# Ternary weights rounded on ScalarE, H moved from one DMA queue, earlier first-weight loads, and the output bias added on VectorE

## What was changed

- The two comparisons of a weight piece become one VectorE clip to the range of plus and minus the scale, in place, and two ScalarE activations: one multiplies by the inverse scale and adds the rounding constant, the next subtracts it and writes FP8. The temporary TM goes away.
- The sums of ternary pieces move from GpSimd to VectorE, each made one step later; GpSimd keeps the loads and stores.
- Both blocks' H moves are issued by SyncE, and the second quantisation follows the take of A12 instead of that of S2.
- In the last tile SyncE issues the bias and f1q's groups before the stores, or between them and the loads of XA; the turns of the quantised x of the last three tiles come later, in the second stage.
- `skip_b` moves from GpSimd to VectorE, after the sums and before the takes.

```diff
-    TERN = {t: (2, 6, 9, 14, 15, 17, 18) for t in range(NT)}
+    TERN = {t: (2, 6, 9, 10, 12, 14, 15, 17, 18) for t in range(NT)}
...
 # sync_prog
+            if t == NT - 1:
+                load_b1()
+                load_f1(0, 5)
             for b in range(2):
                 store_xq(t - 1, b)
-            if t > 1:
-                for b in range(2):
-                    turn_xq(t - 2, b)
             if t == NT - 1:
-
+                for g in range(1, 5):
+                    load_f1(g, 9)
                 q.wait_ge(v_z, 2 * NT)
                 for i in range(3):
                     load_xa(i)
...
+                for g in range(5, 8):
+                    load_f1(g, 13)
+            elif t > 1:
+                for b in range(2):
+                    turn_xq(t - 2, b)
...
-        load_ab(e, q, 0)
+        load_ab(0)
         load_xa(3)
         for b in range(2):
             store_xo(NT - 1, b)
-        for b in range(2):
-            turn_xq(NT - 2, b)
+        load_ab(1)
         for b in range(2):
             store_xq(NT - 1, b)
         for b in range(2):
             q.wait_ge(d_xo[2 + b], 16 * (NT // 2))
         for b in range(2):
-            turn_xq(NT - 1, b)
+            q.wait_ge(d_xq[b], 16 * NT)
...
-                load_ab(e, q, i)
+                load_ab(i)
+                load_ab(i + 1)
+            if p <= 3:
+                for b in range(2):
+                    turn_xq(NT - 4 + p, b)
...
 # pool_prog: step_2 loads and stores; its four tensor_tensor sums are gone, and skip_b is gone
-            for j in range(i - 2, i):
-                skip_b(j)
...
 # act_prog
+        def convert(t, n):
...
+                    q.wait_ge(v_cl, i + 1)
+                    q.wait_ge(g_set, 5)
+                    e.activation(out=w[:], in_=w[:], func=AF.Identity, bias=MAGICS[:, 0:1],
+                                 scale=INV[:, wi:wi + 1]).then_inc(a_tm, 1)
...
+                    e.activation(out=RB[j], in_=w[:], func=AF.Identity, bias=MAGICS[:, 1:2],
+                                 scale=1.0, saturate=False).then_inc(a_tb, 1)
...
+                if fs - 1 in TERN[t]:
+                    convert(t, 1)
...
-            if i % 2:
-                load_ab(e, q, i)
...
 # dve_prog, step(i)
+            if i:
+                sums_2(i - 1)
...
-            e.tensor_scalar(out=TM[:], in0=w[:], scalar1=TH[:, 0, wi:wi + 1], scalar2=None,
-                            op0=ALU.is_gt, saturate=False).then_inc(v_tm, 1)
...
-            e.scalar_tensor_tensor(out=RB[j], in0=w[:], scalar=TH[:, 1, wi:wi + 1], in1=TM[:],
-                                   op0=ALU.is_lt, op1=ALU.subtract, reverse1=True,
-                                   saturate=False).then_inc(v_tn, 1)
+            e.tensor_scalar(out=w[:], in0=w[:], scalar1=SW[:, wi:wi + 1], scalar2=NEGSW[:, wi:wi + 1],
+                            op0=ALU.min, op1=ALU.max).then_inc(v_cl, 1)
...
+            for j in range(i - 2, i):
+                skip_b(j)
             for P in dn_order(p - 1):
                 take(p - 1, P)
-                if i < NB and P in (A11, S2):
-                    quant_h(i + (P == S2))
+                if i < NB and P in (A11, A12):
+                    quant_h(i + (P == A12))
```

More of the change, by code:

```diff
@@ L145, in build @@
     TO = [sbA(s1, "TO%d" % i, [128, 512], FP8) for i in range(2)]
-    TM = sbA(s1, "TM", [128, 512], FP8)
     SM = sbA(s1, "SM", [128, 112], F32)
@@ L155, in build @@
     SUM2 = small(2)
-    TH = small(4).rearrange("p (a b) -> p a b", a=2)
+    INV = small(2)
+    NEGSW = small(2)
+    MAGICS = small(2)
     LLS = small(2)
@@ L240, in build @@
     v_q = sem("v_q")
-    v_tm = sem("v_tm")
-    v_tn = sem("v_tn")
-    g_tt = sem("g_tt")
+    v_cl = sem("v_cl")
+    v_tt = sem("v_tt")
+    a_tm = sem("a_tm")
+    a_tb = sem("a_tb")
     v_qr = sem("v_qr")
@@ L265, in build @@
     a_h, a_hsq = sem("a_h"), sem("a_hsq")
-    g_sc, g_c, g_xb = sem("g_sc"), sem("g_c"), sem("g_xb")
+    g_sc, g_c, v_xb = sem("g_sc"), sem("g_c"), sem("v_xb")
     NG = NF
@@ L273, in build @@
     P2_FIRST = min(P2)
-    TERN = {t: (2, 6, 9, 14, 15, 17, 18) for t in range(NT)}
-    TERN[P2_FIRST] = (9, 14, 15, 17)
+    TERN = {t: (2, 6, 9, 10, 12, 14, 15, 17, 18) for t in range(NT)}
+    TERN[P2_FIRST] = (9, 10, 12, 14, 15, 17)
     TERN[NT - 1] = (2, 4, 6, 8, 9)
@@ L350, in moved @@
         return d_ab[i // 2 % 2][i % 2], 256 * (i // 4 + 1)
[L353 to L363, removed]
     def sync_prog(e):
@@ L400, in load_xa, with load_b1, load_f1 @@
                                 "w c a n -> w (c a n)")).then_inc(d_xa[i % 3], 16)
+        def load_b1():
+            q.wait_ge(p_val, NG * (NT - 1) + 5)
+            e.dma_start(out=B1T[:], in_=brow(b1d, F2)).then_inc(d_b1, 16)
+        def load_f1(g, fs):
+            q.wait_ge(p_val, NG * (NT - 1) + fs)
+            for i in range(4):
+                q.wait_ge(d_ts[i], F1_STORED[i])
+            part = f1h[g].rearrange("a r t -> (a r) t")
+            for k in range(4):
+                e.dma_start(out=f1q[32 * k:32 * (k + 1), g].rearrange("p (c e) t -> p c (e t)", e=2),
+                            in_=part[256 * k:256 * (k + 1)].rearrange(
+                                "(c w e) t -> w c (e t)", c=4, e=2)).then_inc(d_f1[g], 16)
         for b in range(2):
@@ L449, in load_xo, with load_ab @@
             e.dma_start(out=XO[i % 4][:], in_=rows(xoh, i)).then_inc(d_x2[i % 4], 16)
+        def load_ab(i):
+            p, b = divmod(i, 2)
+            q.wait_ge(v_hs, i + 1)
+            if p >= 2:
+                q.wait_ge(p_dn, 7 * (p - 1))
+            dst = AB[p % 2][b][:].rearrange("p h c t e -> p (h c) (t e)")
+            src = H[b][:].rearrange("p (k c n) -> p k c n", k=4, n=64)
+            for a in range(4):
+                for k in range(4):
+                    e.dma_start(out=dst[32 * k:32 * (k + 1), :, 64 * a:64 * (a + 1)],
+                                in_=src[32 * a:32 * (a + 1), k]).then_inc(d_ab[p % 2][b], 16)
         def store_out(i):
@@ L454, in store_out @@
             e.dma_start(out=rows(out, i), in_=XO[i % 4][:]).then_inc(d_out[i % 4], 16)
-        q.wait_ge(v_tn, NPC)
+        q.wait_ge(a_tb, NPC)
         e.dma_start(out=B2T[:], in_=brow(b2d, D)).then_inc(d_b2, 16)
-        load_ab(e, q, 0)
+        load_ab(0)
         load_xa(3)
@@ L560, in load_2 @@
             else:
-                q.wait_ge(v_tn, i - NTQ + 1)
+                q.wait_ge(a_tb, i - NTQ + 1)
             e.dma_start(out=TQ[i % NTQ][:], in_=piece(FT[PIECES[i][0]], i)).then_inc(
@@ L565, in store_b, with store_t, store @@
         def store_b(i):
+            q.wait_ge(a_tb, i + 1)
             e.dma_start(out=weight_part(i), in_=RB[i % 4]).then_inc(d_ts[i % 4], 16)
-        def sum_2(quad, W, a, b):
-            if quad or W in (T3, T4):
-                q.wait_ge(g_tt, SUM_AT(quad, W))
+        def store_t(quad, W):
+            q.wait_ge(v_tt, SUM_AT(quad, W) + 1)
             n = RB_OF[W]
[L572 to L580, removed]
             e.dma_start(out=sum_part(quad, W), in_=RB[n]).then_inc(d_ts[n], 16)
         def step_2(i):
-            q.wait_ge(v_tn, i + 1)
-            if i + NTQ < NPC:
-                load_2(i + NTQ)
+            if NTQ <= i + 2 < NPC:
+                load_2(i + 2)
+            if i:
+                store(i - 1)
+        def store(i):
             if i < NF1P:
@@ L592, in step_2 @@
                 store_b(i)
[L593 to L599, removed]
+            for W in ((), (T1,), (T2, T3), (T4,))[n]:
+                store_t(quad, W)
         e.memset(NEGH[:], -0.5).then_inc(g_set, 1)
@@ L603, in pool_prog @@
         e.memset(NEG1[:], -1.0).then_inc(g_set, 1)
+        e.memset(MAGICS[:, 0:1], MAGIC).then_inc(g_set, 1)
+        e.memset(MAGICS[:, 1:2], -MAGIC).then_inc(g_set, 1)
         e.dma_start(out=IDB[:], in_=identd).then_inc(d_id, 16)
@@ L665, in pool_prog @@
                     pieces(t, 1)
+                if last and fs == 10:
+                    store(NPC - 1)
             if not last:
+                pieces(t, 2)
+                stats_e(t, 0)
                 pieces(t, 3)
-                stats_e(t, 0)
-                pieces(t, 4)
         def scale_in(i):
@@ L700, in chain @@
                             scalar2=1.0 / 127.0, op0=ALU.mult, op1=ALU.mult).then_inc(g_c, 1)
[L702 to L705, removed]
         def load_f2(n):
@@ L813, in abs_pieces @@
                     nxt[0] += 1
+        def convert(t, n):
+            for _ in range(n):
+                if t in P2 and done[0] < P2[t].stop:
+                    i = done[0]
+                    w, j = TQ[i % NTQ], i % 4
+                    wi = PIECES[i][0]
+                    q.wait_ge(v_cl, i + 1)
+                    q.wait_ge(g_set, 5)
+                    e.activation(out=w[:], in_=w[:], func=AF.Identity, bias=MAGICS[:, 0:1],
+                                 scale=INV[:, wi:wi + 1]).then_inc(a_tm, 1)
+                    q.wait_ge(a_tm, i + 1)
+                    if i >= 4:
```

(58 more changed lines are left out.)

## What the kernel has to compute

```python
x = x + attn(layernorm(x))     # rmsnorm, x@B, scan h = lam*h + bu, h@C, rmsnorm, silu(z@w1)*(z@w3) @ w2
# then, for x of 4096 rows a core:
def act_quant(x):
    scale = 127.0 / clip(max(abs(x), axis=-1), 1e-5)
    return clip(round(x * scale), -128, 127) / scale
def weight_quant(w):
    scale = 1.0 / clip(mean(abs(w)), 1e-5)
    return clip(round(w * scale), -1, 1) / scale          # ternary
def bitlinear(x, w, b):
    return act_quant(rmsnorm(x)) @ weight_quant(w).T + b
h = gelu(bitlinear(layernorm(x), w1, b1))                 # 1024 -> 4096
x = x + bitlinear(h, w2, b2)                              # 4096 -> 1024
```

## Where the time went without the edit

| | before |
|---|---|
| time, median of 3 | 2118.26 us |
| time of the profiled execution | 2123.91 us |
| its span, slowest core | 2122.4 us |
| spans of the 8 cores | 2101.2 to 2122.4 us |
| TensorE busy, granted clock on that core | 1900.3 us (90%), 0.961 |
| VectorE / ScalarE / GpSimd busy | 1444.6 / 715.7 / 678.4 us |
| chain that ended last, largest shares | PE 34%, DVE 18%, ACTq 12%, issue 12%, POOL 9% |

### One profiled run, no edit

One profiled execution on the slowest core, in us unless ns is written; L12 is line 12 of the kernel. 1 busy time (PEld: TensorE's weight loads), 2 busy tenths in 40 slices (PEclk: granted clock), 3 DMA queues, 4 the chain that ended last, 5 costly groups with the idle time before them and its releaser, 6 DMA issues.

```text
span 2122.4 us, 36632 instructions; the slowest of 8 cores (2101.2 to 2122.4 us)
## 1 busy us (share of the span) xinstructions
PE 1900.3 (90%) x11650; PEld 1134.3 (53%) x11650; DVE 1444.6 (68%) x2031; ACT 715.7 (34%) x1590; POOL 678.4 (32%) x1087
## 2 busy tenths in 40 slices
PE   3798999999999999889976979999889989998988
PEld 2675677777777766666663334443334433433433
DVE  4427455657888878877864757777666766777664
ACT  3213556643333322222213413333333322333330
POOL 2002111224444456667561332222212222222211
PEclk9999999999999999999998989999999999999999
DMA  9943666644335433343347864343344444333333
GB/s 193 166 85 108 159 170 192 198 132 123 107 114 145 125 124 111 108 130 112 93 129 156 180 145 88 65 80 62 74 86 90 90 88 87 81 52 66 80 76 80
DMA packets 412351, 241.25 MB, mean 114 GB/s; under 512 B 351104, under 2 KB 356224, under 8 KB 410752
## 3 DMA queue, kind: packets, MB, share of 16 engines
q1 hardware_dynamic: 238592, 118.54, 22.4%
q0 software_dynamic: 19968, 70.01, 13.6%
q10 hardware_dynamic: 153600, 50.36, 12.1%
HBM read 169.35 MB, written 61.87 MB: 109 GB/s over the span
## 4 chain that ended last, share of the span: by engine, by line
PE 34%; DVE 18%; ACTq 12%; issue 12%; POOL 9%; DMA 8%; ACT 5%; SPq 2%; DVEq 1%; POOLq 0%
PE psG L981 12%; ACTq L362 12%; PE psG L1116 7%; PE psO L1144 5%; PE psO L992 4%; PE psBU L1116 3%; DVE H L1489 2%; DMA w<-w13T 2%; DMA TQ<-f1T 2%; ACT H L903 2%; DVE H L1302 2%; POOL TO L578 1%; DVE PRE L1463 1%; DVE XO L1522 1%; SPq L440 1%
## 5 line engine op out<-in xcount | busy, mean ns | idle before, releaser
L981 PE MATMUL psG<-ZT,w 128*128 128x256 bf16 x5376 | 630.3, 279 | 65.2 <-DVE GV L1246 52.0
L981 PEld LDWEIGHTS psG<-ZT,w 128*128 128x128 bf16 x5376 | 533.0, 100 | 156.0 <-issue 75.1
L1116 PE MATMUL psG<-f1q,XA 128*128 128x512 fp8e4 x1536 | 364.9, 395 | 68.9 <-DVE PRE L1463 53.2
L903 ACT ACTIVATE H<-PRE 128x512 f16<-128x512 f32 x256 | 158.2, 618 | 544.0 <-issue 483.5
L1116 PEld LDWEIGHTS psG<-f1q,XA 128*128 128x128 f16 x1536 | 152.9, 100 | 266.0 <-issue 98.4
L992 PE MATMUL psO<-w2sb,GV 128*128 128x512 bf16 x1256 | 276.1, 379 | 0.0
L1472 DVE TENSOR_REDUCE MX<-H 128x1 f32<-128x512 f16 x256 | 174.8, 683 | 144.5 <-ACT H L903 140.5
L787 ACT ACTIVATE GS<-psG 128x256 bf16<-128x256 f32 x352 | 132.5, 380 | 413.4 <-PE psG L981 405.5
L1246 DVE TENSOR_TENSOR GV<-GS,psG 128x256 bf16<-128x256 bf16 x336 | 138.9, 415 | 173.5 <-ACT GS L787 169.7
L1144 PE MATMUL psO<-f2q,AB 128*128 128x512 fp8e4 x1024 | 232.6, 381 | 11.6 <-DVE XO L1522 9.2
L683 POOL TENSOR_SCALAR R<-MR 128x1 f32<-128x1 f32 x32 | 18.6, 582 | 657.0 <-DVE MR L1481 656.9
(11 more groups left out here) (118 smaller groups left out, 2028.8 us busy)
## 6 DMA issues: line engine op xcount, KB each, us to landing
X<-x SPq DMA_DIRECT2D x32, 512.0 KB, 4.5
xoh<-X SPq DMA_DIRECT2D x32, 512.0 KB, 4.5
TQ<-f1T ACTq DMA_DIRECT2D x64, 256.0 KB, 4.4
TQ<-f2T ACTq DMA_DIRECT2D x64, 256.0 KB, 3.7
TQ<-f1T POOLq DMA_DIRECT2D x64, 256.0 KB, 3.7
TQ<-f2T POOLq DMA_DIRECT2D x64, 256.0 KB, 3.5
AB<-H SPq DMA_DIRECT2D x256, 64.0 KB, 2.3
AB<-H ACTq DMA_DIRECT2D x256, 64.0 KB, 4.4
```

The costliest lines, as they stand in the source:

```text
L903: e.activation(out=H[i % 2][:, g * 512:(g + 1) * 512], in_=PRE[n % 4][:], func=AF.Gelu).then_inc(a_h, 1)
L981: mm = e.matmul(psG[n % 3][0:fsz, k * TT:(k + 1) * TT], w13[:, at:at + fsz], ZT[:, c, :], start=(c == 0), stop=(c == NC - 1))
L1116: mm = e.matmul(PS6[n % 4][:], xa(i, ch), f1q[:, g, ch, :], start=(ch == 0), stop=(ch == NC - 1))
```

## On the chip

Faster: a run takes 3.3% less time than it did.

| | before | after |
|---|---|---|
| time, median | 2118.26 us (3 runs) | 2048.47 us (4 runs) |
| ratio, 95% interval | | 0.9665 [0.9638, 0.9692] |
| spans of the 8 cores in the profiled execution | 2101.2 to 2122.4 us | 2036.4 to 2048.6 us |
| TensorE busy / granted clock, slowest core | 1900.3 us / 0.961 | 1869.0 us / 0.977 |
| VectorE / ScalarE / GpSimd busy | 1444.6 / 715.7 / 678.4 us | 1366.9 / 906.5 / 533.1 us |

The kernel became 69.8 us faster (2118.26 - 2048.47). In some executions one half of the chip had a lower granted clock and the time was longer; every time and ratio here is of the others.

The account below looks back on a forecast made before the run. TensorE was taken to bound the kernel, the change acting on its waits: 49 + 20 - 15 + 5 + 13 + 12 = 84 us faster, less perhaps 4 us of clock, gave 2038 us, 8 times in 10 between 2005 and 2078 us.

Parts of the forecast that it names:

- ScalarE freed of the issue: Second stage: SyncE alone issuing ends TensorE's PRE waits, 49 us, and about 20 us of slow matmuls behind them.
- slow matmuls: Second stage, behind PRE waits: 8 matmuls take 2.65 us where 24 take 5.34 us without a wait; about 20 us back.
- The bias add on VectorE: Second stage: skip_b twice ahead of the first take, about 1.2 us each; 15 us lost over 15 periods.
- GpSimd no longer holding up the quantisation: Second stage: quant_h no longer held up, 3.18 us against 1.23 us; VectorE less behind, within the 15 us loss counted.
- The change of stage: Between stages: earlier loads give back 13 us of the 15.7 us f1q wait; 5 us back at the first take.
- The first stage: First stage: VectorE sheds about 1.3 us for each of 128 pieces; 12 us back of 44.7 us GV waits.
- The clock: Whole kernel: a busier TensorE gets a lower clock, costing perhaps 4 us.
- The strongest way to the other side: Conversions delay silu and z copies 6 us a tile, takes wait 3 us more a period: about 2130 us; no chance given.

Follow-up runs that it names:

- the ternary part alone: Kernel before with only VectorE's clip and ternary sums, ScalarE's two activations and the pieces' new places: 2114.4 us, ratio to before 0.9981.

## Review

### Why the prediction was right, and where its terms were off

The prediction said 2038 us, 8 times in 10 between 2005 and 2078 us; measured were 2048.47 us. Main cause, direction and range were right. That the sum came so near is in part luck, as terms that missed cancelled. In the pairs of blocks, from about 1250 us to the end, it counted 54 us gained; 56.0 us were measured, but as 86.2 us from the moves of H, less 33.3 us for the bias adds, plus 3.1 us for all else. At the change of stage it counted 18 us, and 15.6 us were measured as the difference of two larger amounts. The 12 us of the first stage came to about 4 us when that part was tried alone and to nothing in the whole change.

The main cause is that ScalarE no longer issues 16 DMAs for every odd block. Before, that took it 16.4 us in which it computed no GELU; the four buffers PRE ahead of it filled, and TensorE stood still. With both blocks' moves on SyncE and nothing else changed, the kernel took 2043.34 us instead of 2118.5 us (the kernel before on the same chip), ratio 0.9648 [0.9626, 0.967]; with everything changed but this, it took 2142.02 us.

- **ScalarE freed of the issue**, forecast 49 us of waits and 20 us of slow matmuls behind them. The move alone cut the stretch of the pairs from 859.2 to 773.0 us, so 86 us and not 69. The 49.2 us of waits for PRE went in full; the busy time of the matmuls of up fell from 493.4 to 469.2 us over the whole kernel, 24 us for 20; and the waits for takes inside the pairs fell from 23.5 to 10.7 us, 13 us that the sum didn't have as a gain of its own: with GELU in time, VectorE seems less behind at the end. The slow matmuls are ones at the lower granted clock (0.50 from 1444.0 to 1446.5 us, behind a wait of 3.49 us). Of the 86 us, 12 were lost again: the same part made the change of stage 11.7 us longer.
- **The bias add on VectorE**, forecast at 15 us lost in 15 pairs. It lost about 33: with the add back on GpSimd the pairs took 769.9 us instead of 803.2, and the kernel 2013.31 us. This is the step that was mis-sized most. It counted VectorE's smaller lag as room for the adds. In fact the first take came just in time for the third product once the lag was gone, so nearly all of the 2.35 us a pair was waited for (27 us of waits, 33.9 against 6.5), and in 4 of the pairs the 16 matmuls behind the wait took 5.3 instead of 3.6 us (183.6 against 176.9 us of busy time in the products that read the sums). With the same adds made earlier, among the groups of the next up, the pairs took 765.8 us: it was the place that cost, not the load.
- **GpSimd no longer holding up the quantisation** was named as relief. The stretch was real (3.18 us against 1.23 us for a pass), but with the adds on GpSimd and the second quantisation at its new place that pass stayed at 1.23 us and the pass before it took 1.50 us instead of 1.28, so most of that relief was to be had without moving the adds. Nor was it worth much: with the moves alone, where the stretch was still there, the pairs took only 3.1 us more.
- **The change of stage**, forecast 13 us from earlier weight loads and 5 us at the first take. The stretch became 15.6 us shorter, near to that, but as a difference of two larger things. With ScalarE still issuing the odd moves the rest of the change made it 27.9 us shorter; the odd moves on SyncE then took 12.3 us of that back. The waits for the first weight (15.7 us) went, and the first take's wait shrank from 14.1 to 4.0 us. Against this stands a wait of 16.2 us that the prediction didn't see: the first odd block's move now stood behind two stores of x in SyncE's order and then ran beside the loads of the second weight; its slowest DMA landed after 23.5 us, and GELU waited 18.8 us for it. With that move issued ahead of the stores the kernel took about 2033 us.
- **The first stage**, forecast 12 us back. With the ternary part alone the kernel took 2114.4 us instead of 2118.5, ratio 0.9981 [0.9962, 0.9999], some 4 us, and in the whole change stage one ended 1.8 us later than before. TensorE's waits for VectorE between 600 and 1060 us fell from 33.8 to 5.8 us, but 27.2 us of waits for ScalarE's u and 3.0 us for its copy of u stood in their place. The prices were off: VectorE sheds 0.9 us a piece and not 1.3 (the two comparisons took 0.59 and 0.84 us, the clip takes 0.55) and takes on sums of 0.69 us, and ScalarE's two activations take 0.81 and 0.72 us, not 0.62 each. But the step failed on the waits: it took the relief of the waited-for engine for a gain and charged the new work only by its duration. In the trace ScalarE stands 115.4 us in front of conversions whose clip is not made, and in the two longest waits for u VectorE had itself stood 6.3 us in front of a sum, for the store of an earlier sum to free its buffer. No run tried these orders one by one.
- **The clock**, forecast to cost perhaps 4 us on a busier TensorE. It went the other way: the granted clock on the slowest core was 0.977 after 0.961.

The strongest way to the other side had ScalarE's conversions delay silu and the copies of z, and the takes wait 3 us more for each pair, for about 2130 us. It was right in kind twice: waits for ScalarE are where the first stage's gain went, though in front of u, and the bias adds cost some 2.2 us a pair (33.3 us in 15 pairs). Together they were far from large enough to turn the result.

### What to carry to other kernels

An engine that computes on the path should not issue a long row of small DMAs: the profile doesn't count the issue as busy time (this ScalarE showed 34% busy), and it appears as "issue" idle in front of its next instruction. Work moved to an engine with idle time is free only at a place where that engine isn't waited for; the same two adds cost 33 us ahead of a take and nothing among the groups of up. Where one issuer gets all the queues, put the transfer that a compute engine waits for ahead of stores that nobody waits for yet (15 us here). And count the waits of moved work, not only its duration: in the first stage's trace a sum that waited 6.3 us for a store held up the clip behind it, and with it the work of two other engines.

### What the runs showed of the hardware that was not expected

Sixteen small DMAs (64 KB each by the profile's issue list) took SyncE 10.77 us to issue when they stood ahead of the two stores and the weight loads, and 18.99 us when they came 7 us later, among them; the slowest then landed after 23.5 us instead of 5.8 us. The same issue on ScalarE was slower than on SyncE in the kernel before, 16.42 us against 10.52 us for 16 in one pair of blocks, with a median landing time of 4.4 us against 2.3 us; no run here separates the engine from the moment at which it issued.

Waits of the same length were not followed by the same clock. In the kernel after, TensorE waited 2.1 us for the take in 13 of the 14 pairs between the first and the last (2.4 us in the other); behind 4 of these waits 16 matmuls took about 5.3 us, behind the others 3.61 us. From 1283.5 to 1286.0 us, in one of the slow groups, the granted clock was 0.53, from 1446.4 to 1450.0 us, in one of the others, 1.00. No run here shows what decides it.
